# Attention's finished rows scattered into a second dense copy of x2, and its softmax laid on 80 partitions

### Which function is being tuned?

```python
edge_index = jnp.stack([src, dst])
x = _layernorm(x + _L0_gnn_ref(x, edge_attr_4, edge_attr_8, edge_index, ...))
x = _layernorm(x + _L1_gnn_ref(x, edge_index, ...))          # x2
x = _layernorm(x + _L2_gnn_ref(x, edge_index, edge_attr_8, ...))
x = _layernorm(x + _L3_gnn_ref(x, edge_index, ...))

def _L2_gnn_ref(x, edge_index, att_bias, Wq, bq, Wk, bk, Wv, bv, Wo, bo):   # 8 heads of 64
    q, k, v = (x @ Wq + bq), (x @ Wk + bk), (x @ Wv + bv)    # each reshaped to (n, H, DK)
    logits = jnp.einsum('ehd,ehd->eh', q[rows] * scale, k[cols]) + att_bias
    row_max = jax.ops.segment_max(logits, rows, num_segments=n)
    p = jnp.exp(logits - row_max[rows])
    att = p / jax.ops.segment_sum(p, rows, num_segments=n)[rows]
    y = jax.ops.segment_sum(att[:, :, None] * v[cols], rows, num_segments=n)
    return y.reshape(n, H * DK) @ Wo + bo

def gcn_conv(x, edge_index, W, b):                           # the fourth layer calls it twice
    h = x @ W
    msg = h[src] * norm[:, None]                             # edges and self-loops
    return jax.ops.segment_sum(msg, dst, num_segments=n) + b
```

### Which lines change?

Node_mlp stores every tile of x2 twice, in `x2` and in `x2_attended`. Edge_attend no longer adds the bias: GpSimd adds the rows of x2 to the sums by an accumulating gather, and scatters the rows that are the last of their source node into `x2_attended`; the other rows get an index past the table and are dropped. "e3" and node_conv1 read `x2_attended`, without the accumulating gather of `attended`, and VectorE adds the attention's output bias to every row. The softmax works on 80 partitions (8 heads by 10 chunks of 512 edges): a scan each way over each chunk, an exchange of the chunk ends through TensorE and two short scans, and the scans again from the carried values; this is done for the maximum and for the sum. Edge_logits keeps its logits untransposed, builds the masks of the chunks and the scatter indices, and loads and splits the weight `wo`.

```diff
-def edge_sums(nc, g, tag, rows, out, comp=None, comp_order=0, by_degree=False, normed=True, in_order=False, then=None):
+def edge_sums(nc, g, tag, rows, out, comp=None, comp_order=0, bias=None, by_degree=False, normed=True, in_order=False, then=None):
...
-            skewed(pool, ET, ([] if in_order else [(0, gather)]) + ([(2, add_sums)] if normed else []), S)
+            skewed(pool, ET, ([] if in_order else [(0, gather)]) + ([(2, add_sums)] if comp is not None else []), S)
...
+            def add_bias(i, s):
+                dve.wait_ge(got_x[s], i * 16 + 16)
+                if isinstance(i, int) and i * S + s == 0:
+                    dve.wait_ge(bias_in, 16)
+                nc.vector.tensor_tensor(x[s][:, :], x[s][:, :], bias_row[:, :], ALU.add).then_inc(biased, 1)
...
-                dve.wait_ge(got_c[s], i * 16 + 16)
+                if bias is None:
+                    dve.wait_ge(got_c[s], i * 16 + 16)
+                else:
+                    dve.wait_ge(biased, t + 1)
...
-            skewed(dve, ET, [(-1, stage), (6, coefs), (4, measure), (lag - 1, masks), (4, aggregate)] if normed else
+            skewed(dve, ET, [(-1, stage), (6, coefs)] + ([] if bias is None else [(3, add_bias)])
+                   + [(4, measure), (lag - 1, masks), (4, aggregate)] if normed else
...
-def edge_logits(nc, g, x, weights, biases, v_dram):
...
+        w_next = Weights(nc, ctx, then, w_parts.full[0:1])
...
+                if isinstance(t, int) and t == K:
+                    w_next.highs(act)
...
+            nc.vector.memset(shared[:, :], -1.0)
+            nc.vector.memset(next_T[:, :], -1.0).then_inc(key_cleared, 1)
...
+            def joins():
+                dve.wait_ge(key_chunks, (3 * HEADS + 2) * 16)
+                nc.vector.tensor_tensor(g.joined[:, :], shared[:, 0:CHUNK + 1], shared[:, 1:CHUNK + 2], ALU.is_equal)\
+                  .then_inc(joins_ready, 1)
+                dve.wait_ge(joins_ready, 1)
+                nc.vector.tensor_scalar(g.gap[:, :], g.joined[:, :], 1.0, BIG, ALU.subtract, ALU.mult)
+                for b in range(2):
+                    nc.vector.tensor_reduce(g.whole[:, b:b + 1], g.joined[:, b:CHUNK + b], AX.X, ALU.min)
+                nc.vector.scalar_tensor_tensor(g.end_T[:, :], g.iota[0:ET, :], float(N), key_T[:, :], ALU.add, ALU.subtract)
+                nc.vector.tensor_tensor(next_T[:, :], next_T[:, :], key_T[:, :], ALU.is_equal).then_inc(ends, 1)
+                dve.wait_ge(ends, 1)
+                nc.vector.tensor_tensor(next_T[:, :], next_T[:, :], g.end_T[:, :], ALU.mult).then_inc(ends, 1)
+                dve.wait_ge(ends, 2)
+                nc.vector.tensor_tensor(g.end_T[:, :], next_T[:, :], key_T[:, :], ALU.add)
...
-                nc.vector.scalar_tensor_tensor(logit[:, s, :], dots[:, s, :], float(DK) ** -0.5,
+                nc.vector.scalar_tensor_tensor(g.logits[:, s, :, bass.ds(i, 1)].rearrange("p h c -> p (h c)"), dots[:, s, :], float(DK) ** -0.5,
...
+                if isinstance(t, int) and t == K:
+                    w_next.lows(dve)
+                if isinstance(t, int) and t == K + 2:
+                    joins()
...
+                flat = g.key_dram[0].rearrange("(a n) -> a n", a=1)
+                sp.dma_start(next_T[0:ET - 1, :], flat[:, 1:EPAD - P + 1].rearrange("a (t p) -> (a t) p", p=P)).then_inc(key_chunks, 16)
+                sp.dma_start(next_T[ET - 1:ET, 0:P - 1], flat[:, EPAD - P + 1:EPAD]).then_inc(key_chunks, 16)
+                for h in range(HEADS):
+                    sp.dma_start(shared[h * NCH:(h + 1) * NCH, 1:CHUNK + 1], chunks[:, :]).then_inc(key_chunks, 16)
+                    sp.dma_start(shared[h * NCH + 1:(h + 1) * NCH, 0:1], chunks[0:NCH - 1, CHUNK - 1:CHUNK]).then_inc(key_chunks, 16)
+                    sp.dma_start(shared[h * NCH:(h + 1) * NCH - 1, CHUNK + 1:CHUNK + 2], chunks[1:NCH, 0:1]).then_inc(key_chunks, 16)
+            sp.wait_ge(w_parts.low, 1)
+            w_next.load(sp)
...
+        ahead, behind, p = sb("ahead", [ROWS, CHUNK]), sb("behind", [ROWS, CHUNK]), sb("p", [ROWS, CHUNK])
+        whole, broken = sb("whole", [1, 2, ROWS]), sb("broken", [1, 2, ROWS])
+        before, after = sb("before", [1, ROWS + 1]), sb("after", [1, ROWS + 1])
+        carried, inverse = sb("carried", [ROWS, 2]), sb("inverse", [P, 4, ROWS])
+        psL, psW, psE, psC = pb("psL", [ROWS, CHUNK]), pb("psW", [1, 2, ROWS]), pb("psE", [1, 2, ROWS]), pb("psC", [ROWS, 2])
...
         @block.vector
         def _(dve):
                 ins.then_inc(chain, 1)
                 dve.wait_ge(chain, n_chain[0])
...
-            link(nc.vector.tensor_tensor(joined[:, 1:EPAD], g.key_row[0:HEADS, 0, 1:EPAD],
-                                         g.key_row[0:HEADS, 0, 0:EPAD - 1], ALU.is_equal))
-            link(nc.vector.tensor_scalar(gap[:, :], joined[:, :], 1.0, BIG, ALU.subtract, ALU.mult))
-            link(nc.vector.tensor_tensor_scan(upto[:, :], gap[:, 0:EPAD], g.logits_T[:, :], -BIG, ALU.add, ALU.max))
-            link(nc.vector.tensor_tensor_scan(backwards(top), backwards(gap[:, 1:EPAD + 1]), backwards(upto),
-                                              -BIG, ALU.add, ALU.max))
-            nc.vector.tensor_tensor(p[:, :], g.logits_T[:, :], top[:, :], ALU.subtract).then_inc(centred, 1)
+            def both_ways(step, data, op0, op1, start, rows):
+                gate = g.gap if op0 == ALU.add else g.joined
+                nc.vector.tensor_tensor_scan(ahead[:, :], gate[:, 0:CHUNK], data, start, op0, op1)
+                nc.vector.tensor_tensor_scan(backwards(behind[:, :]), backwards(gate[:, 1:CHUNK + 1]), backwards(data),
+                                             start, op0, op1).then_inc(ends_ready, 1)
+                dve.wait_ge(ends_turned, step)
+                nc.vector.tensor_tensor_scan(before[:, 1:ROWS + 1], rows[:, 0, :], psE[:, 0, :], 0.0, op0, op1)
+                nc.vector.tensor_tensor_scan(backwards(after[:, 0:ROWS]), backwards(rows[:, 1, :]), backwards(psE[:, 1, :]),
+                                             0.0, op0, op1).then_inc(carry_ready, 1)
+                dve.wait_ge(carry_turned, step)
+                link(nc.vector.tensor_copy(carried[:, :], psC[:, :]))
+                nc.vector.tensor_tensor_scan(ahead[:, :], gate[:, 0:CHUNK], data, carried[:, 0:1], op0, op1)
+                link(nc.vector.tensor_tensor_scan(backwards(behind[:, :]), backwards(gate[:, 1:CHUNK + 1]), backwards(data),
+                                                  carried[:, 1:2], op0, op1))
+            nc.vector.memset(before[:, :], 0.0)
+            nc.vector.memset(after[:, :], 0.0)
+            dve.wait_ge(whole_turned, 1)
+            link(nc.vector.tensor_copy(whole[:, :, :], psW[:, :, :]))
+            link(nc.vector.tensor_scalar(broken[:, :, :], whole[:, :, :], 1.0, BIG, ALU.subtract, ALU.mult))
+            dve.wait_ge(laid, 1)
+            both_ways(1, psL[:, :], ALU.add, ALU.max, -BIG, broken)
+            link(nc.vector.tensor_tensor(ahead[:, :], ahead[:, :], behind[:, :], ALU.max))
+            nc.vector.tensor_tensor(p[:, :], psL[:, :], ahead[:, :], ALU.subtract).then_inc(centred, 1)
             dve.wait_ge(expd, 1)
-            link(nc.vector.tensor_tensor_scan(upto[:, :], joined[:, 0:EPAD], p[:, :], 0.0, ALU.mult, ALU.add))
-            nc.vector.tensor_tensor_scan(backwards(top), backwards(gap[:, 1:EPAD + 1]), backwards(upto),
-                                         -BIG, ALU.add, ALU.max).then_inc(att_ready, 1)
+            both_ways(2, p[:, :], ALU.mult, ALU.add, 0.0, whole)
+            link(nc.vector.tensor_tensor(ahead[:, :], ahead[:, :], p[:, :], ALU.subtract))
+            nc.vector.tensor_tensor(ahead[:, :], ahead[:, :], behind[:, :], ALU.add).then_inc(sums_ready, 1)
             dve.wait_ge(turned, 1)
             link(nc.vector.reciprocal(inverse[:, :, :], psS[:, :, :]))
-            nc.vector.tensor_tensor(g.att[:, :, :], psP[:, :, :], inverse[:, :, :], ALU.mult)
-            weights.lows(dve)
+            tiles = g.att[:, :, :].rearrange("p (c j) h -> p j h c", j=4)
+            by_chunk = lambda ap: ap.rearrange("p (h c) -> p h c", h=HEADS)
+            for j in range(4):
+                nc.vector.tensor_tensor(tiles[:, j, :, :], by_chunk(psP[:, j, :]), by_chunk(inverse[:, j, :]), ALU.mult)
...
+            act.wait_ge(ends_laid, 1)
+            nc.scalar.activation(g.end_row[:, :], psN[:, :], ACT.Copy)
             act.wait_ge(centred, 1)
...
         def _(pe):
-            pe.wait_ge(att_ready, 1)
-            for t in range(ET):
-                nc.tensor.transpose(psP[:, t, :], p[:, t * P:(t + 1) * P], g.ident[0:HEADS, 0:HEADS])
-                last = nc.tensor.transpose(psS[:, t, :], top[:, t * P:(t + 1) * P], g.ident[0:HEADS, 0:HEADS])
+            rows = g.ident[0:ROWS, 0:ROWS]
+            for b in range(2):
+                last = nc.tensor.transpose(psW[0:1, b, :], g.whole[:, b:b + 1], rows)
+            last.then_inc(whole_turned, 1)
+            for j in range(4):
```

(124 more changed lines are left out.)

84 lines of the change are left out of this document (29 added, 55 removed).

### Where does the old version spend its time?

The page is one execution under the profiler, slowest core; times in us unless marked ns, Lnnn a source line. Parts: engine busy times, 40 slices in busy tenths (PEclk is TensorE's granted clock), DMA queues, the critical chain, the costliest instruction groups (busy, mean ns, idle before and its releaser), DMA issues. The chain is left out here.

```text
span 2632.9 us, 40562 instructions
## 1 busy us (share of the span) xinstructions
PE 2122.5 (81%) x10406; PEld 1713.3 (65%) x10406; DVE 1660.8 (63%) x4694; ACT 1155.6 (44%) x2341; POOL 1339.7 (51%) x1008
## 2 busy tenths in 40 slices
PE   6789967549999998699999349946388777669998
PEld 4667745437777777588888248834366655558877
DVE  5747744457888886455555767735355555447777
ACT  1456645426556564311111114435366666554444
POOL 1456634377777773222221003368476666358886
PEclk9889987869999998799999669979699999889999
DMA  1044459878787782422222013369899999689998
GB/s 34 12 142 155 150 160 237 213 151 174 159 177 157 163 179 61 176 86 88 85 88 68 28 56 128 126 168 249 198 271 284 279 285 279 192 291 281 319 319 257
DMA packets 249600, 455.82 MB, mean 173 GB/s; under 512 B 41347, under 2 KB 43725, under 8 KB 249244
## 3 DMA queue, kind: packets, MB, share of 16 engines
q0 software_dynamic: 88240, 177.74, 35.0%
q1 hardware_dynamic: 161260, 276.95, 30.1%
HBM read 297.08 MB, written 157.49 MB: 173 GB/s over the span
## 5 line engine op out<-in xcount | busy, mean ns | idle before, releaser
L619 PE MATMUL e_ps<-e_m,e_same 128*128 128x256 f32 x320 | 100.5, 443 | 124.9 <-DVE e_carry L548 119.6
L699 POOL DMA_INDIRECT el_xs<-x,el_idx x40 | 40.8, 1021 | 289.9 <-DVE el_idx L785 286.7
L957 POOL TENSOR_TENSOR ea_biased<-ea_sums,ea_bias_row 128x512 f32<-128x512 f32 x40 | 52.1, 1303 | 250.4 <-ACT ea_sums L1037 250.4
L771 ACT ACTIVATE el_xT_hi<-el_psT 128x512 fp32r<-128x512 f32 x80 | 43.5, 595 | 308.3 <-PE el_psT L745 308.3
L1208 POOL DMA_INDIRECT nm_u<-x_sums,nm_idx x79 | 127.0, 1607 | 95.8 <-issue 55.1
L1196 POOL DMA_INDIRECT nm_x<-messages,nm_idx x79 | 130.3, 1649 | 85.6 <-DMA nm_x<-in_x_dram 68.9
L1461 POOL DMA_INDIRECT n_x<-attended,n_idx x79 | 122.3, 1548 | 99.5 <-issue 38.1
L619 PEld LDWEIGHTS e_ps<-e_m,e_same 128*128 128x128 f32 x320 | 63.5, 213 | 155.8 <-DVE e_carry L548 126.2
L1637 POOL DMA_INDIRECT n_v<-conv_sums,n_idx x79 | 123.6, 1564 | 49.5 <-DMA n_v<-conv_hidden 25.4
L624 PE MATMUL e_ps<-e_sums,e_carry 128*128 128x256 f32 x468 | 133.0, 410 | 15.7 <-ACT e_sums L587 15.7
L1467 POOL DMA_INDIRECT n_v<-x_sums,n_idx x79 | 122.3, 1549 | 44.3 <-issue 13.7
(11 more groups left out here) (328 smaller groups left out, 7022.7 us busy)
## 6 DMA issues: line engine op xcount, KB each, us to landing
n_x<-x SPq DMA_DIRECT2D x156, 256.0 KB, 9.4
x_sums<-e_sums SPq DMA_DIRECT2D x80, 256.0 KB, 4.4
nm_x<-in_x_dram SPq DMA_DIRECT2D x78, 256.0 KB, 4.5
x<-nm_y SPq DMA_DIRECT2D x78, 256.0 KB, 8.5
x<-n_x SPq DMA_DIRECT2D x78, 256.0 KB, 10.8
conv_hidden<-n_gz SPq DMA_DIRECT2D x78, 256.0 KB, 11.3
n_v<-conv_hidden SPq DMA_DIRECT2D x78, 256.0 KB, 7.7
out_dram<-n_y SPq DMA_DIRECT2D x78, 256.0 KB, 7.5
```

The source lines that it names most:

```text
L619: last[c] = nc.tensor.matmul(ps[c][s % B][:, 0:HALF], same[s][:, :], part[:, half[c]], start=n == 0, stop=alone and part is parts[-1])
```

### How long did it take before?

| | |
|---|---|
| median time, three runs | 2633.99 us |
| the profiled execution | 2634.65 us, span 2632.9 us |
| busy: PE, DVE, ACT, POOL | 81%, 63%, 44%, 51% |
| node_mlp stores its tiles of x2 | 601.7 to 1078.0 us |
| edge_logits: from its first gather to its last logits | 1082.0 to 1472.3 us |
| edge_softmax: from its first instruction to attend's first load of v | 1474.4 to 1551.0 us |
| edge_attend: to its last rows on GpSimd | 1551.0 to 1724.2 us |
| "e3": from its first gather to its last store | 1729.6 to 1874.2 us |
| node_conv1: from its first load to its last store | 1877.8 to 2262.0 us |
| "e4": from its first gather to its last store | 2266.0 to 2348.2 us |
| node_conv2, 79 tiles | 2351.8 us to the end |

### What was expected?

Stages run one after another, each priced alone: softmax bound by a VectorE chain, node_conv1 by full DMA engines, attend by PE. Terms 48 + 69 + 20 + 5 - 10 - 6 = 126 us less gave 2508 us, range 2465 to 2555.

### Faster or slower?

Faster: a run takes 6.7% less time than it did.

The changed kernel takes 2464.18 us (median of four, 2451.01 to 2475.06) against 2640.15 us for the kernel before, measured beside it: a ratio of 0.9329, 95% interval 0.9256 to 0.9402, so about 176 us less. Its profiled execution took 2475.06 us; the kernel before was profiled at 2634.65 us.

The account below looks back on a forecast made before the run.

Parts of the forecast that it names:

- The softmax: edge_softmax, to attend's first load: the chain of VectorE falls from some 76 us to 28 us, about 48 us less.
- Edge_logits: edge_logits: loses a small transpose per tile from a full PE, gains masks and a weight split on VectorE; 5 us less.
- node_conv1: node_conv1: DMA engines full; without one accumulating gather 3.6 us a tile instead of 4.4, 384 us become about 315, 69 less.
- e3: Stage e3, at 3.1 us a tile: without the second gather about 2.6 us a tile, 20 us less.
- Edge_attend: edge_attend: gather of 6.2 us and scatter of about 5 us fill the four-tile turn of 16 us; with tail 10 us more.
- The second store of x2: node_mlp: the second store costs 6 us more.
- The feared case: edge_attend at 8 us a tile (160 us more), node_conv1 at its old pace: 2727 us; slower by over 1% given 0.01.

### Why the sum fell short of the gain

**The main cause of the measured outcome.** The change takes one accumulating gather per tile out of e3 and node_conv1, and lays the softmax on ten times the partitions. Putting only the gather back, with the bias add on VectorE kept, brought the kernel from 2464.18 to 2591.82 us: e3 from 111.4 to 154.4 us and node_conv1 from 303.5 to 390.3 us. The new softmax alone, with everything else as before, took the kernel from 2639.37 to 2579.92 us. These two are 128 and 59 us; edge_attend gives back about 10 us of them. In e3 the gather cost the time because GpSimd prepares one gather after the other, 3.15 us a tile; in node_conv1 GpSimd's time, the longer chain of each tile and the moving of the rows shared it.

**The softmax: right, a little undersized.** The prediction scaled the scans by their length, 10.81 us for 5120 values to 1.1 us for 512, and expected 28 us from entry to attend's first load. A scan took 1.19 to 1.28 us and the whole passage 25.1 us, 54.7 us less than before instead of 48. Half of the difference is that the prediction took its 28 us with the stage's entry from 76 us without it (79.8 us with it). The gain is not the scans' alone: the masks (5.48 and 2.82 us) and the split of `wo` (2.28 us) left this chain too, for edge_logits, and 80 small transposes, for which VectorE had waited 8.8 us, became 8. The Trainium skill, VectorE: DVE Perf Modes, section "Why `tensor_reduce` can't reduce along partition axis", says that each partition is a pipeline of its own and the engine streams along the free dimension. The trace agrees: eight scans over rows a tenth as long cost about 10 us in all, although each direction is now scanned twice, where four cost 43 us.

**Edge_logits: right in size.** It was to get 5 us shorter, by a small transpose per tile that left a full PE; it went from 389.2 to 384.7 us (383.9 to 386.3 in the other six runs), with the masks and the split of `wo` now inside it. The 40 transposes had kept PE busy for 10.8 us; that they are the reason was not tried by itself.

**node_conv1: the step that failed beside e3; the right gather, mis-sized, and only part of the reason.** The prediction took the DMA engines for the bound, since their share stood at 1.10 in the kernel before, and took 3.6 us a tile after, from node_conv2's 275 us for 79 tiles and a margin for VectorE: 69 us less. The gain was 85 us. The tiles ran 3.43 us apart (267.4 us over 78 steps), against 4.38 before, and that is 13 of the 16 us it fell short: the first tile was stored after 32.2 us, near what the prediction left for it. Two things made the 3.6 too high. The 275 us hold node_conv2's start as well, while its steps were 3.23 us apart (251.6 us over 78). And VectorE was put at 2.6 us plus 0.69 for the add, 3.3 us a tile, where it was busy 216.68 of 260 us, 2.9 us a tile. The margin for it was not needed: with the bias add left out the stage took 302.2 us, the same within the scatter, and PE was the bound at 95% busy. The reading of the share as the only bound was the other weak step. A gather whose indices all point past the table, so that no row moves, still cost 351.2 - 303.5 = 48 us of the 87; 19 us of these were GpSimd's time for preparing it (322.8 us with an empty gather that nobody waits for), 28 us the link that it puts between a tile's load and its statistics, with GpSimd's wait for the load. The rows themselves were the other 39 us. These shares hold for adding the parts in that order, from one run each for the two middle steps. GpSimd alone needed 3.70 us a tile for its two gathers (1.55 + 0.30, twice) and so would have held the stage above the 3.43 us it reached, whatever the DMA engines did.

**e3: the step that failed.** The prediction put the DMA share of 0.86 and GpSimd's 102.82 busy us of 155 side by side without saying which of them paced the stage, and gave 2.6 us a tile after the change, without naming what would hold it there, and so 20 us. The gain was 37 us. What had paced e3 was GpSimd: 1.54 + 0.30 + 1.01 + 0.30 = 3.15 us a tile, with gather after gather and no wait between beyond the 0.30 us. An empty gather kept e3 at 152.8 us, with the DMA share halved to 0.47, and an empty one that nobody waits for at 141.2 us, with the tiles 3.08 us apart (120.2 us over 39) as against 3.12 before and 2.27 after. After the change VectorE is the limit: its bias adds start 2.31 us apart (90.2 us over 39), it is busy 90.89 of 100 us, and without the add e3 took 89.3 us instead of 111.4. The prediction's 2.6 is what one gets from VectorE's 75.14 busy us over the whole stage for 40 tiles, 1.88 us, with 0.69 for the add. The steady window has 70.55 us for about 40, 1.76 us, and with the add's 0.68 less 0.14 for the index copy that goes, 2.3 us. The Trainium skill, Perfetto Trace Analysis, sections "DMA Instruction — SWDGE (GPSIMD)" and "What 'DMA-bound' means", says that the profiled interval of a gather on GpSimd ends when its descriptors are written, not when the rows have moved, and that a queue whose track is solid with such intervals is a bound of its own. The trace agrees for e3: the median is 1.54 us in the kernel before, where the rows move, and 1.54 us for the empty gather that nobody waits for. GpSimd's track is not quite solid here, since 0.30 us stay between two gathers.

**Edge_attend: right.** The prediction had the gather and the scatter, the latter queued two tiles behind, just fill the turn of four buffers, and 10 us for that and the tail. The stage grew by 11.8 us in the profiled run: 6.3 us over its 39 steps and 7.1 us from the last sums to e3, less 1.6 us at its start. ScalarE waited 57.7 us in 28 times for a scatter to free its buffer. In the five other runs with the new attend it took 184.4 to 191.6 us, against 178.3 and 178.6 us with the old one.

**The second store of x2: too dear in the prediction, 6 us.** The profiled run shows +11 us up to edge_logits, but the five other kernels with two stores reached that point at 1070.0 to 1083.1 us, and the two with one store at 1081.0 and 1082.0 us. What the second store costs lies within that scatter; PE was busy 337.00 of 360 us in node_mlp before, with the DMA share at 0.68 there and 0.78 after. The same scatter would account for the profiled execution, 2475.06 us, being above the median of 2464.18 us; the other three executions have no trace to show it.

The terms were 48 + 69 + 20 + 5 - 10 - 6 = 126 us; measured they are 55 + 85 + 37 + 4 - 12 and nothing that shows for the store, 169 us, and the medians lie 176 us apart. Of the 50 us between forecast and medians, e3 and node_conv1 make 33, the softmax and the store 13; the rest lies within the scatter of the executions. The time ended just below the range of 2465 to 2555 us, whose lower end was 43 us under the forecast. The feared case, four buffers too few in attend at 8 us a tile and VectorE's in-order wait holding node_conv1 back, did not come: 4.22 us a tile, and 3.43 us in node_conv1.

### What carries over to other kernels?

Before a gather is put down to the DMA engines, add up GpSimd's intervals and the gaps between them (0.30 us here) for one tile: if they make the tile's period, GpSimd's queue is the bound, whatever the busy share says. A DMA share near 1.0 shows no bound by itself (node_conv1 has 1.02 at PE's pace and 1.10 at the slow one). The time from issue to landing helps to tell them apart, 4.6 against 12.8 us here, but not by itself either: with one more plain load per tile it rose only to 5.6 us, and the stage still lost 31 us. Size what is left by the steady part of a stage: a whole stage divided by its tiles gave 3.48 us where the steps were 3.23 (node_conv2), and 1.88 where they were 1.76 (VectorE in e3).

### What did the runs show of the hardware beyond that?

- In e3 and node_conv1 an accumulating gather of 128 rows of 2 KB takes GpSimd 1.54 to 1.55 us (medians) with its rows or, when nobody waits for it, with none, against 1.01 us for a plain one, and 0.30 us pass before the next. With an accumulating gather in front of VectorE's bias add it grew in e3, to 1.63 us with rows and 1.69 us with none in the mean, up to 2.07 us; why was not tried.
- An accumulating gather with every index past its table lands in 3.2 us in e3, where one with rows landed in 6.0 us, so half of the time from issue to landing remains though no row moves.
- With five transfers of 256 KB per tile the core moved 324 GB/s when four of them were plain, and 281 GB/s when three were. In the first case the gathers took 38.1% of the engines' time for 18.10 MB and the plain transfers 68.1% for 69.35 MB: about twice the time per MB.
